# Output projection's first weights in the base weights' region, both tiles' sums in banks that come free early, low halves on GpSimd

## What was changed

Wo's pieces 0 to 3 are loaded in the middle of the loop into the region where the base weights stood, pieces 4 to 12 into the group regions, 13 to 15 into the first slots again; the base weights are loaded last, into group regions whose Wo pieces are used. The gate and LoRA weights ("ag", "lb") are loaded earlier. GpSimd makes the low halves of Wo's pieces 0 to 6, in four parts each, VectorE those of pieces 7 to 15 (two of them in the loop) and of the base weights. The sums move to banks 2 and 0 (first tile) and 1 and 5 (second), with waits of their own, and 20 half pieces, 10 of each tile, stand between the phases of the last passes, where 8 of the first tile stood. The order behind the loop, and that of the last base, gate and LoRA products, changes, and GpSimd's bias addition waits for the LoRA weights' products.

```diff
-WO_LAG = 4
 WO_PER = 3
+WO_EARLY = 4
 WO_THIRDS = [2, 0, 1]
-WO_SLOTS = 12
-WO_LOOP = 8
+WO_SLOTS = WO_EARLY + 3 * WO_PER
+WO_POOL = 7
+WO_PARTS = 4
+POOL_PER_STEP = 400
+WO_SECOND, WO_RATE = 0, 400
+BASE_AFTER = [WO_EARLY + c // 2 for c in range(KC)]
...
-WO_AHEAD = 4
-WO_TAIL = {(0, "kvB"): [(0, 0), (0, 1)], (0, "t"): [(1, 0)], (0, "pt"): [(1, 1)], (0, "s"): [(2, 0), (2, 1)],
-           (1, "pt"): [(3, 0), (3, 1)]}
-WO_ORDER = []
-for x in range(WO_AHEAD, WO_N + WO_LAG):
-    WO_ORDER += [(1, x - WO_LAG)] + ([(0, x)] if x < WO_N else [])
+WO_TAIL = {(-1, "kvA"): [],
+           (0, "kvB"): [(0, 0, 0), (0, 0, 1), (0, 1, 0), (0, 1, 1)], (0, "v"): [(0, 2, 0), (0, 2, 1), (0, 3, 0), (0, 3, 1)],
+           (0, "t"): [(0, 4, 0), (0, 4, 1)], (0, "pt"): [(1, 0, 0), (1, 0, 1)],
+           (0, "s"): [(1, 1, 0), (1, 1, 1), (1, 2, 0), (1, 2, 1)], (1, "v"): [(1, 3, 0), (1, 3, 1)], (1, "pt"): [(1, 4, 0), (1, 4, 1)]}
+WO_TAIL_SET = {u for units in WO_TAIL.values() for u in units}
+WO_SPLIT = WO_N - 4
+WO_ORDER = [(t, x, y) for x in range(WO_SPLIT) for t in range(TILES) for y in range(2) if (t, x, y) not in WO_TAIL_SET]
+WO_ORDER += [(t, x, y) for t in range(TILES) for x in range(WO_SPLIT, WO_N) for y in range(2)]
...
     def load(eng, piece):
...
+        elif piece[0] == "base":
+            eng.wait_ge(m.wo_used, BASE_AFTER[piece[1]] + 1)
...
     def load(eng, x):
-        if x >= WO_SLOTS:
+        if x < WO_EARLY:
+            eng.wait_ge(m.x_split, 2 * TILES)
+        elif x < WO_SLOTS:
+            eng.wait_ge(m.q_done, (KVH - 2 + (x - WO_EARLY) // WO_PER) * TILES)
+        else:
             eng.wait_ge(m.wo_used, x - WO_SLOTS + 1)
-        elif x < 3 * WO_PER:
-            eng.wait_ge(m.q_done, (KVH - 2 + x // WO_PER) * TILES)
-        else:
-            eng.wait_ge(m.o_copied, STEPS)
...
+    def low(eng, engine, x, done, parts):
         words = slots[x % WO_SLOTS]
...
+        n = N // parts
+        for i in range(parts):
+            if parts > 1:
+                part = x * WO_PARTS + i
+                turn = 1 + part // POOL_PER_STEP if x < WO_EARLY else WO_SECOND + (part - WO_EARLY * WO_PARTS) // WO_RATE
+                eng.wait_ge(m.kt_copied, min(turn + 1, STEPS))
+            part = words[:, i * n:(i + 1) * n]
+            high, rest = halves(part)
+            last = engine.tensor_tensor(rest, part, high, ALU.subtract)
+        last.then_inc(done, 1)
...
-    Y = [[bank[0], bank[1]], [bank[3], bank[4]]]
-    XT = [bank[i][:].rearrange("p (c n) -> p c n", c=4) for i in (5, 6)]
-    F = [[bank[7], bank[2]], [bank[3], bank[4]]]
-    LG, LWT = bank[0], bank[1]
+    Y = [[bank[2], bank[0]], [bank[1], bank[5]]]
+    XT = [bank[i][:].rearrange("p (c n) -> p c n", c=4) for i in (6, 3)]
+    F = [[bank[7], bank[4]], [bank[1], bank[5]]]
+    LG, LWT = bank[0], bank[2]
...
+        if x == 0:
+            if (t, y) == (0, 0):
+                pe.wait_ge(m.kv_copied, KVH)
+            elif (t, y) == (1, 1):
+                pe.wait_ge(m.kt_copied, STEPS)
+                pe.wait_ge(m.kt_high, STEPS)
+                pe.wait_ge(m.eG_done, KVH)
+            else:
+                pe.wait_ge(m.q_read, STEPS - 1 + t)
+                pe.wait_ge(m.qexp_done, STEPS - 1 + t)
...
-        wo_lows = {(STEPS - 2, "pta"): [0], (STEPS - 1, "ss"): [1], (STEPS - 1, "pta"): [2], (STEPS, "ss"): [3], (STEPS, "pta"): [4, 5],
-                   (STEPS + 1, "pta"): [6, 7]}
+        wo_lows = {(STEPS, "pta"): [WO_POOL], (STEPS + 1, "pta"): [WO_POOL + 1]}
...
             out["gates"](pe, 0)
             out["base"](pe, 0, 0)
             out["x_transpose"](pe, 1)
+            out["base"](pe, 0, 1, range(KC // 4))
             out["lw_transpose"](pe, 0)
-            out["base"](pe, 0, 1)
-            out["lora"](pe, 0)
+            out["base"](pe, 0, 1, range(KC // 4, KC))
             out["gates"](pe, 1)
+            for y in range(2):
+                out["lora"](pe, 0, y)
             out["base"](pe, 1, 0)
             out["lw_transpose"](pe, 1)
-            out["base"](pe, 1, 1)
-            out["lora"](pe, 1)
+            out["base"](pe, 1, 1, range(KC // 2))
+            out["lora"](pe, 1, 0)
+            out["base"](pe, 1, 1, range(KC // 2, KC))
+            out["lora"](pe, 1, 1)
...
             att["vector"](dve, between)
-            for x in range(WO_LOOP, WO_N):
-                wo["low"](dve, x)
+            for x in range(WO_POOL + 2, WO_N):
+                wo["low_dve"](dve, x)
+            for c in range(KC):
+                wts["low_base"](dve, c)
```

More of the change, by code:

```diff
@@ L53 @@
 PAIRS = KC // 2
[L54 to L60, removed]
+LOADS = [("w", g, i) for g in range(KVH) for i in range(PAIRS)]
 AUX_PARTS = 4
@@ L64 @@
 SLOT = 2 * GW
-AUX_SEMS = 4
 WO_N = HEADS // 2
-WO_LAG = 4
 WO_PER = 3
+WO_EARLY = 4
 WO_THIRDS = [2, 0, 1]
-WO_SLOTS = 12
-WO_LOOP = 8
-V_LAG = 2
-WO_AHEAD = 4
-WO_TAIL = {(0, "kvB"): [(0, 0), (0, 1)], (0, "t"): [(1, 0)], (0, "pt"): [(1, 1)], (0, "s"): [(2, 0), (2, 1)],
-           (1, "pt"): [(3, 0), (3, 1)]}
-WO_ORDER = []
-for x in range(WO_AHEAD, WO_N + WO_LAG):
-    WO_ORDER += [(1, x - WO_LAG)] + ([(0, x)] if x < WO_N else [])
+WO_SLOTS = WO_EARLY + 3 * WO_PER
[4 more added lines that the diff above has]
+BASE_AFTER = [WO_EARLY + c // 2 for c in range(KC)]
+V_LAG = 2
+WO_TAIL = {(-1, "kvA"): [],
[3 rows of a table added]
+WO_TAIL_SET = {u for units in WO_TAIL.values() for u in units}
+WO_SPLIT = WO_N - 4
+WO_ORDER = [(t, x, y) for x in range(WO_SPLIT) for t in range(TILES) for y in range(2) if (t, x, y) not in WO_TAIL_SET]
+WO_ORDER += [(t, x, y) for t in range(TILES) for x in range(WO_SPLIT, WO_N) for y in range(2)]
 def constants():
@@ L503, in weights_stage @@
     sem = m.sem
-    w_in, aux_in = [sem(f"w_in{i}") for i in range(RING)], [sem(f"aux_in{i}") for i in range(AUX_SEMS)]
-    w_first, w_second, w_ready, aux_ready = sem("w_first"), sem("w_second"), sem("w_ready"), sem("aux_ready")
+    w_in, base_in = [sem(f"w_in{i}") for i in range(RING)], [sem(f"base_in{i}") for i in range(KC)]
+    ag_in, lb_in = sem("ag_in"), sem("lb_in")
+    w_first, w_second, w_ready, aux_ready, base_ready = (sem(n) for n in ("w_first", "w_second", "w_ready", "aux_ready", "base_ready"))
+    thirds = m.Wg_words
+    per = KC * GW // HID
+    homes = [thirds[WO_THIRDS[c // per]][:, (c % per) * HID:(c % per + 1) * HID] for c in range(KC)]
+    m.BT = [[halves(words)[i] for words in homes] for i in range(2)]
     def home(piece):
@@ L512, in home @@
             return words, io["wqkv"][g, :, 2 * i * GW:(2 * i + 2) * GW], w_in[(g * PAIRS + i) % RING], g // 3 + 1
-        turn = AUX.index(piece)
         if piece[0] == "base":
-            words, src = m.base[:, piece[1] * HID:(piece[1] + 1) * HID], io["base"][piece[1]]
-        elif piece == "ag":
-            words, src = m.AG_words[:], io["ag"]
-        else:
-            words, src = m.LB_words[:], io["lb"]
-        return words, src, aux_in[turn % AUX_SEMS], turn // AUX_SEMS + 1
+            return homes[piece[1]], io["base"][piece[1]], base_in[piece[1]], 1
+        if piece == "ag":
+            return m.AG_words[:], io["ag"], ag_in, 1
+        return m.LB_words[:], io["lb"], lb_in, 1
     def split(eng, g, i):
@@ L528, in split, with aux_split, base_split @@
             positive(eng, w_second, i + 1 - FIRST_POOL)
-    def aux_split(eng, piece):
-        eng.wait_ge(aux_ready, AUX.index(piece) + 1)
+    def aux_split(eng):
+        eng.wait_ge(aux_ready, 2)
+    def base_split(eng):
+        eng.wait_ge(base_ready, KC)
     def load(eng, piece):
@@ L564, in low_later, with low_base @@
         low(dve, nc.vector, ("w", g, i), w_ready)
-    m.weights_split, m.aux_split = split, aux_split
-    return dict(load=load, low_later=low_later, low_first=low_first, low_pool=low_pool, low_aux=low_aux)
+    def low_base(dve, c):
+        low(dve, nc.vector, ("base", c), base_ready)
+    m.weights_split, m.aux_split, m.base_split = split, aux_split, base_split
+    return dict(load=load, low_later=low_later, low_first=low_first, low_pool=low_pool, low_aux=low_aux, low_base=low_base)
 def wo_weights_stage(nc, io, m):
@@ L575, in wo_weights_stage @@
     wo_in = [sem(f"wo_in{i}") for i in range(WO_SLOTS)]
-    wo_low = sem("wo_low")
-    m.wo_used = sem("wo_used")
+    wo_first, wo_later = sem("wo_first"), sem("wo_later")
     N = 2 * HID
[L579 to L582, removed]
+    early = [m.base[:, i * N:(i + 1) * N] for i in range(WO_EARLY)]
+    slots = early + [m.Wg_words[third][:, i * N:(i + 1) * N] for third in WO_THIRDS for i in range(WO_PER)]
@@ L583, in wo_weights_stage @@
     m.WoS = [halves(words) for words in slots]
     def low_done(eng, x):
-        eng.wait_ge(wo_low, x + 1)
+        if x < WO_POOL:
+            eng.wait_ge(wo_first, x + 1)
+        else:
+            eng.wait_ge(wo_later, x - WO_POOL + 1)
     def load(eng, x):
-        if x >= WO_SLOTS:
+        if x < WO_EARLY:
[3 more added lines that the diff above has]
+        else:
```

(91 more changed lines are left out.)

## The computation

```python
h = tok(A_abslog, A_phase, x, 1024)                  # 64 positions x 1024, per sequence
h = h + attn(layernorm(h), Wq, Wk, Wv, Wo)
h = h + ffn(layernorm(h), gate_w, base_w, base_b, lora_A, lora_B)

def attn(hs, Wq, Wk, Wv, Wo):                        # 32 heads, 8 key/value heads, 128 wide
    q, k, v = hs @ Wq, hs @ Wk, hs @ Wv
    g = k
    ...
    o_lin = gla_scan(softmax(q), softmax(k), v, log_sigmoid(g) / 16)
    y = sliding_window_attn(rope(q), rope(k), v)
    o_ = 0.5 * y + 0.5 * o_lin
    o_ = o_.astype(jnp.bfloat16).astype(jnp.float32)
    return o_.transpose(0, 2, 1, 3).reshape(b, n, H * D) @ Wo      # 4096 x 1024

def ffn(x, gate_w, base_w, base_b, lora_A, lora_B):  # 8 experts, top 2, rank 16
    logits = x @ gate_w.T
    weights, selected = top_k(logits, 2); weights = softmax(weights)
    result = x @ base_w.T + base_b
    ...
    return result + 2.0 * lora_out
```

## Where the time went without the edit

| | |
|---|---|
| time before, median of 3 runs | 362.01 us (361.29 to 363.06) |
| the profiled execution's own time | 361.66 us |
| its span (slowest core, core 4) | 359.9 us, the 8 cores 356.3 to 359.9 us |
| TensorE busy | 301.8 us (84%), 2016 matmuls |
| VectorE busy | 272.7 us (76%) |
| ScalarE busy | 155.8 us (43%) |
| GpSimd busy | 63.6 us (18%) |
| 60 to 230 us: TensorE, VectorE, GpSimd busy of 170 us | 163.88, 150.50, 34.23 us |

### Its profile

How to read it: one execution, slowest core, us unless ns; L and a number is a source line. 1 busy time by engine, 2 the same in 40 slices (tenths; PEclk the granted TensorE clock), 3 DMA queues, 4 the chain that set the end, 5 groups by cost and what they waited for, 6 DMA issues and landing times.

```text
span 359.9 us, 5730 instructions; the slowest of 8 cores (356.3 to 359.9 us)
## 1 busy us (share of the span) xinstructions
PE 301.8 (84%) x2016; PEld 171.8 (48%) x2041; DVE 272.7 (76%) x455; ACT 155.8 (43%) x556; POOL 63.6 (18%) x63
## 2 busy tenths in 40 slices
PE   1307469999899999999999999992859999999896
PEld 0107456465375564655756647541423444445452
DVE  3899956979989979899799898799378577047441
ACT  2926171546565676475656765665222000002100
POOL 0258911650802506100000000000000000014000
PEclk9999957999999999999999999999587999999999
DMA  6992005999095193560831905509102993000011
GB/s 141 312 330 92 2 1 141 274 291 327 25 244 228 44 291 133 118 235 0 221 132 61 290 3 159 193 0 300 52 0 69 286 333 132 0 1 2 0 58 60
DMA packets 10621, 50.20 MB, mean 139 GB/s; under 512 B 1696, under 2 KB 2432, under 8 KB 8544
## 3 DMA queue, kind: packets, MB, share of 16 engines
q1 hardware_dynamic: 10336, 49.42, 43.3%
q10 hardware_dynamic: 256, 0.40, 0.7%
HBM read 48.77 MB, written 1.05 MB: 138 GB/s over the span
## 4 chain that ended last, share of the span: by engine, by line
PE 53%; DVE 29%; issue 8%; ACT 6%; DMA 2%; another core or an unknown queue 2%; DVEq 0%; SPq 0%; ACTq 0%
PE bank L1014 15%; PE bank L679 7%; PE bank L680 7%; PE bank L678 6%; DVE group L551 6%; DVE group L601 3%; PE bank L775 2%; DMA ident_bf<-in_ident_bf 2%; PE bank L716 2%; PE bank L714 2%; PE bank L758 2%; DVE base_parts L328 1%; ACT work L808 1%; DVE work L900 1%
## 5 line engine op out<-in xcount | busy, mean ns | idle before, releaser
L679 PE MATMUL bank<-group,x_high 128*128 128x256 f16 (+1 forms) x256 | 85.7, 335 | 2.3 <-issue 2.2
L680 PE MATMUL bank<-group,x_low 128*128 128x256 bf16 (+1 forms) x256 | 85.5, 334 | 0.0
L678 PE MATMUL bank<-group,x_high 128*128 128x256 bf16 (+1 forms) x241 | 79.9, 332 | 0.7 <-DVE x_low L485 0.7
L551 DVE TENSOR_TENSOR group<-group 128x1536 f16<-128x1536 f32 x30 | 63.2, 2111 | 0.0
L1014 PE MATMUL bank<-group,oT 128*128 128x512 bf16 (+1 forms) x203 | 52.1, 406 | 6.4 <-DVE work L884 5.2
L551 POOL TENSOR_TENSOR base_parts<-base_parts 128x256 f16<-128x256 f32 x32 | 28.9, 938 | 49.8 <-DMA base_parts<-in_base 49.8
L1109 POOL TENSOR_TENSOR h_rows<-h_rows,bias 128x1024 f32<-128x1024 f32 x2 | 4.8, 2390 | 182.6 <-DVE work L1104 182.6
L1014 PEld LDWEIGHTS bank<-group,oT 128*128 128x128 bf16 x208 | 20.4, 99 | 34.7 <-DVE work L884 5.7
L678 PEld LDWEIGHTS bank<-group,x_high 128*128 128x128 f16 x256 | 24.9, 97 | 23.3 <-issue 8.1
L680 PEld LDWEIGHTS bank<-group,x_low 128*128 128x128 f16 x256 | 24.8, 97 | 19.3
L601 DVE TENSOR_TENSOR group<-group 128x2048 f16<-128x2048 f32 x13 | 33.2, 2604 | 0.4 <-DMA group<-in_wo 0.4
(11 more groups left out here) (186 smaller groups left out, 531.5 us busy)
## 6 DMA issues: line engine op xcount, KB each, us to landing
group<-in_wqkv SPq DMA_DIRECT2D x32, 768.0 KB, 12.1
group<-in_wo SPq DMA_DIRECT2D x13, 1024.0 KB, 12.1
base_parts<-in_base SPq DMA_DIRECT2D x8, 512.0 KB, 15.2
work<-in_wo SPq DMA_DIRECT2D x3, 1024.0 KB, 9.9
out_rows<-h_rows SPq DMA_DIRECT2D x4, 256.0 KB, 2.2
ag<-in_ag SPq DMA_DIRECT2D x1, 544.0 KB, 5.9
bias<-in_base_b SPq DMA_DIRECT2D x1, 512.0 KB, 12.2
lb<-in_lb SPq DMA_DIRECT2D x1, 512.0 KB, 13.3
```

The lines of the kernel that those rows point to most:

```text
L551: last = engine.tensor_tensor(rest, part, high, ALU.subtract)
L678: mm(out, xh[:, c, tok], wv[0], start=(c == 0), stop=False, skip_group_check=True)
L679: mm(out, xh[:, c, tok], wv[1], start=False, stop=False, skip_group_check=True)
L680: last = mm(out, xl[:, c, tok], wv[0], start=False, stop=(c == KC - 1), skip_group_check=True)
```

## Expected

The prediction took the output projection (Wo) and the last attention steps to bound the kernel where the change acts. From 362.0 us it subtracted 13 us there and 1.5 us behind the projection: 347.5 us, between 342 and 353.5.

## Measured

Faster: a run takes 2.6% less time than it did.

The changed kernel takes 353.22 us (median of 4 runs, 352.02 to 354.06), the kernel before, run beside it, 362.53 us. The ratio is 0.974, with a 95% interval of 0.9692 to 0.9788: 9.3 us faster. The forecast was 347.5 us, from 342 to 353.5.

A forecast was written before the change was run, and what follows sets the result against it.

The forecast's parts named there:

- GpSimd's seven lows ... while the loop leaves it free: Attention loop: GpSimd makes seven 128x2048 low halves, 7.5 us each, 53 us in all, in time the loop leaves it free.
- The rival: Attention loop, first follow-up: new load order, 4 MB of Wo mid-loop, lengthens steps; time stays 352 to 354 us; no chance given.
- The tail: Last attention steps and output projection: tail ends at 271 us, projection at 312 to 309 instead of 323.75, gaining 13 us.
- the 48 matmuls: Output projection: 48 matmuls, 11.0 us, leave the full stretch for the attention's tail, where TensorE idles 13.1 us.
- The relief: Attention's tail: VectorE's low halves, about 7 us, leave the chain of waits; some inserted matmuls come in.
- The strongest way to a slower kernel: GpSimd stretches VectorE's loop work by 13 us, inserted matmuls delay scores by 9 us: 368 us; chance of slower 0.04.
- VectorE's low halves of the base weights: Behind the loop: eight of about 1.3 us each; VectorE ends near 300 us, ahead of the first residual near 302.
- Behind the projection: After the output projection: new order of the last products and earlier store of one half give about 1.5 us.

## Review

### Why the prediction was near in its sum and wrong in its parts

**Direction and time.** Forecast were 347.5 us and a range from 342 to 353.5; measured were 353.2 us, at the range's upper edge, against 362.5 us before. Two large terms were wrong, with opposite signs. The change wins 17.2 us from the last query product to the end of the projection (84.9 to 67.7 us, mean of the cores) and about 1.2 us behind it, and loses 9.9 us in the attention loop, where I had put nothing. The main cause of the gain is that VectorE makes two low halves of the Wo pieces (a low half is the subtraction that a piece of weights needs before TensorE can use it) in the last attention steps instead of eight (10.1 of the 17.2 us); the main cause of its being so small is that GpSimd makes seven of the sixteen in two unbroken blocks that hold VectorE up in the loop (12.2 us).

**"GpSimd's seven lows ... while the loop leaves it free": this step failed.** I had reckoned 53 us of GpSimd at no cost, with the cost only as the unlikely way to a slower kernel. GpSimd needed less, 21.5 and 17.3 us, and cost much: with these low halves reduced to 16 words a part, and every load, wait and matmul kept, the kernel took 339.8 us, 13.4 less, or 12.5 us by the ratios to the kernel before, 0.974 and 0.9394. The path is VectorE (operations with two SBUF inputs took up to 1523 ns instead of 690, those with an input in PSUM 706 at most), then TensorE, which waited 4.03 us for it at once. TensorE's granted clock was at its lower level, 1.2 GHz, after that wait (0.50 from 218 to 222 us). But what VectorE's operations took too long adds up to 13.0 us in the mean of the cores (0.3 us at most with the low halves reduced), against 12.2 us lost, so the loss is VectorE's delay and no further price of the clock shows in it. "Free" was read from GpSimd's own idle time; what counted was VectorE's, busy 150.50 of 170 us in the loop before. The rival, that 4 MB of Wo loads in the middle of the loop delay the steps, is excluded by the same run, which had those loads.

**The tail: 13 us forecast, 17.2 measured, with the shares wrong.** I gave most of it to the 48 matmuls, 11.0 us, that leave the full stretch behind the loop and go into the tail, the last attention steps, where TensorE idles: 20 half pieces of Wo, four matmuls each, stand there instead of 8. With only their placing undone the kernel took 355.5 us, and tail and projection 3.8 us longer: that is what the filling is worth once VectorE is relieved. The 48 matmuls make the projection's rest 11 us shorter, but the tail that takes them in 6 us longer on the slowest cores (27 against 21 us). The relief I put at about 7 us of low halves on the chain, of which the tail would keep 3.8. With the low halves given back to VectorE, and 8 half pieces in the tail, tail and projection took 81.6 us, and with GpSimd's low halves 71.5: 10.1 us. So the relief, a term of the sum, was mis-sized: 10.1 us for 3.8. As I read it, the chain of waits shows only the part of a low half that held up the next operation at that moment (1.36 us of the first, 5.06 us of the pair), while the six low halves that leave are 15.6 us of VectorE's time at 2.6 us each, and without them VectorE's whole sequence moves up. TensorE's granted clock was 0.66 and 0.78 in 10 us windows of the tail with VectorE's low halves, 0.93 and 0.90 with GpSimd's; how the 10.1 us divide between the two wasn't separated. The remaining 3.3 us of the 17.2, between 84.9 and 81.6 us, came with the new banks, regions and order together; the banks of before put back alone cost 1.2 us. What makes the other 2 us wasn't separated.

**The strongest way to a slower kernel** was GpSimd stretching VectorE's work by 13 us in the loop, and the inserted matmuls delaying the scores by 9 us. The first half came true: VectorE's work was stretched by 13.0 us, and the loop lost 9.9 us against the kernel before and 12.2 against the run without GpSimd's low halves. The second didn't: with 20 half pieces TensorE is busy for 25.48 of 27 us of the tail, and tail and projection are shorter with them than with 8. I should have given this way a good part of the chances as a loss within the gain, not 0.04 as a slower kernel.

**VectorE's low halves of the base weights** ahead of the first residual were forecast to fit. They did, though later than the 300 us forecast: VectorE ended them at 307.0 us, and the first residual, at 311.8 us, waited 4.8 us for the projection, not for them. **Behind the projection** 1.5 us were forecast and about 1.2 measured, by the mean spans.

**The gain that was there to be had.** With the same low halves let go to GpSimd in portions, two parts of 128x512 a step and later four, the kernel took 339.7 us, 22 us below the kernel before beside it. The loss in the loop is not the price of GpSimd's work as such, but of how it stands beside VectorE's: in portions it stretched VectorE's operations by 1.7 to 2.4 us in all. Whether the small amount in a step or its place behind VectorE's signal does it stays open.

### What to carry to other kernels

An engine that idles is not free where it shares something with the busy one: before moving work to GpSimd, look at which VectorE operations beside it read two tensors from SBUF, and let the work go in portions behind a signal of VectorE's, placed where VectorE's next operations read PSUM. Both together took the loss away here; neither was tried alone. Adding up what VectorE's operations take beyond their shortest tells whether the sharing costs anything. What a VectorE operation is worth in a latency-bound tail can be more than the piece of it that the chain of waits shows: 10.1 us here, where I had put 3.8. Once the cause of the gaps is removed, filling them is worth little, 3.8 us for 11 us of matmuls here; what it is worth with the cause still there wasn't run.

### What the runs showed of the hardware that I had not expected

- Smaller GpSimd instructions don't make its interference milder with certainty. In parts of 128x128 (one every 0.31 us in the stretch where VectorE's operation stood) five cores lost almost nothing, but on three cores one VectorE operation of 0.69 us took 8.9 to 9.3 us while more than twenty GpSimd instructions went by. In parts of 128x512 the longest delay of the same kinds of operations was under 0.9 us. Why it hits some cores and not others stays open.
- GpSimd's time for the same 128x512 part was 1.02 us where two ran in 2.04 us, and 1.88 us where two ran in 3.76 us. VectorE was at operations with an input in PSUM beside the first pair, and at a 128x1536 low half with both inputs in SBUF, which took 2.20 us, beside the second.
